# Causal masks of a small attention from spare rows of the strips, triangle products inside blocks of 32 tokens, and the Newton steps of the norms on GpSimd

### What does this kernel compute?

```python
h = concat([tokenise(x), txt], axis=1)                    # (16, 114, 256)
h = h + attention(layernorm(h))
h = h + experts(layernorm(h))                             # 8 experts, routed by weight

# attention, B = 16, T = 114, C = 256, 16 heads of 16, latent width 128
c_kv = x @ W_dkv.T
q = (x @ W_dq.T @ W_uq.T).reshape(B, T, nh, hs)
q_lat = einsum('bqhd,hdl->bhql', q, k_eff)
attn = einsum('bhql,bkl->bhqk', q_lat, c_kv) / sqrt(hs)
attn = where(tril(ones((T, T))), attn, -inf)              # the causal mask
attn = softmax(attn, axis=-1)
y = einsum('bhql,hld->bqhd', einsum('bhqk,bkl->bhql', attn, c_kv), v_eff)
```

### Which lines change?

The two 114x114 masks go. Scores: a bank is now opened by a product of `later` with `keys` over the 32 rows of a strip; three rows of it put a large negative number on every key that lies in a later block of 32 tokens than the query. Transposed scores: those rows are put into `mdiag` and the former tile of ones, so that the product of the maxima opens the bank and masks later blocks as well. In both forms `triangles` then adds the mask inside the four diagonal blocks, by 16 products of 32 rows and 128 columns (4 blocks x 4 strips; 72 columns in the last block). `keys` and `later` are built on GpSimd, transposed on TensorE and copied by ScalarE at the start.

Besides, the Newton steps of eight norm chains go to GpSimd (`scales`), with seeds from VectorE (`seeds`); the chains of the first tile and tokens and that of the last eight images before the experts stay on VectorE. The normalisation ahead of the experts comes one image later. The scores of images 0 and 1 and the transposed scores of image 0 come before the last embedding tile and the latents and projections of the second pair. The filler tile shrinks. Semaphores are renamed.

```diff
+BLOCKED = 1.0e38
+BLOCKS = 4
...
-        causal = sb(upto_attention, "causal", [T, T], BF16)
-        causal_t = sb(upto_attention, "causal_t", [T, T], BF16)
+        causal = sb(upto_attention, "causal", [128, STRIP], BF16)
+        causal_t = sb(upto_attention, "causal_t", [128, STRIP], BF16)
+        unit = sb(upto_attention, "unit", [128, 7 * STRIP], BF16)
+        later = sb(upto_attention, "later", [128, T], F32R)
         column = sb(upto_attention, "column", [128, 2 * PT + 6])
-        ones_r = sb(upto_attention, "ones_r", [128, T], F32R)
+        keys = sb(upto_attention, "keys", [128, T], F32R)
...
+        CHAINS = ((1, 3), (3, 6), (Z_COL[2], Z_COL[3]), (Z_COL[3], Z_COL[4] + 1), (H_COL[9], Z_COL[5] + 1),
+                  (0, 4), (H_COL[12], NCOL), (4, 8))
+        THIRD = (5, 7)
+
+        def chain_columns(k):
+
+            first, last = CHAINS[k]
+            w = TW if k < 2 else T
+            arrays = (mv3, rstd3, offset3, nt3) if k in THIRD else (mv, rstd, offset, nt)
+            return (w, slice(first, last)) + arrays
+
...
+            pool.memset(unit[:, :], 0.0).then_inc(unit_set, 1)
+            blocks = Steps(pool, blocks_set)
+            blocks(pool.memset(keys_raw[:, :], 0.0))
+            blocks.then(pool.memset(later_raw[:, :], 0.0))
+            blocks.then(pool.memset(by_strip(keys_raw[:, :])[:, :, 0:NB], 1.0))
+            for r in range(BLOCKS - 1):
+                at = NB * (r + 1)
+                first = STRIP * (r + 1)
+                blocks.then(pool.memset(by_strip(keys_raw[first:min(first + STRIP, T), :])[:, :, NB:at + NB], BLOCKED))
+                blocks.then(pool.memset(by_strip(later_raw[0:first, :])[:, :, at:at + 1], -1.0))
             pool.memset(attw_h[:, AQ:AW].bitcast(F32), 0.0).then_inc(pads_set, 1)
             pool.memset(attw_l[:, AQ:AW].bitcast(F32), 0.0).then_inc(pads_set, 1)
 
+            scaling = Steps(pool, pool_step)
+
+            def scales(k):
+
+                w, at, _, r, o, newton = chain_columns(k)
+                v, yy, t = newton[0:w, 0, at], r[0:w, at], newton[0:w, 1, at]
+                pool.wait_ge(seeds_ready, k + 1)
+                for _ in range(3):
+                    scaling.then(pool.tensor_tensor(t, yy, yy, ALU.mult))
+                    scaling.then(pool.tensor_tensor(t, t, v, ALU.mult))
+                    scaling.then(pool.tensor_scalar(t, t, -0.5, 1.5, ALU.mult, ALU.add))
+                    scaling.then(pool.tensor_tensor(yy, yy, t, ALU.mult))
+                pool.tensor_tensor(o[0:w, at], o[0:w, at], yy, ALU.mult).then_inc(scales_ready, 1)
+
+            scales(0)
...
-            patch_scales(1, 3, 1)
+
...
             embeddings(1)
-            patch_scales(4, 2, 2)
+            scales(1)
+            scales(2)
             embeddings(2)
-            embeddings(3)
...
+                if n == 1:
+                    scales(3)
+                if n == 2:
+                    embeddings(3)
+                    embeddings(4)
+                if n == 3:
+                    scales(4)
+                if n == 4:
+                    embeddings(5)
+                if n == 5:
+                    scales(5)
+                if n == 6:
+                    scales(6)
+                if n == 9:
+                    scales(7)
...
+            act.wait_ge(ident_ready, 3)
+            act.wait_ge(unit_set, 1)
+            for i in range(NB):
+                act.copy(unit[strip(i), 3 * STRIP:4 * STRIP], ident[strip(i), strip(i)]).then_inc(unit_set, 1)
+                act.copy(causal[strip(i), :], triangle[0][strip(i), strip(i)]).then_inc(unit_set, 1)
+                act.copy(causal_t[strip(i), :], triangle[1][strip(i), strip(i)]).then_inc(unit_set, 1)
...
+            act.wait_ge(blocks_ps, 1)
+            act.copy(keys[:, :], trans[:, 0:T]).then_inc(blocks_ready, 1)
+            act.copy(later[:, :], trans[:, T:2 * T]).then_inc(blocks_ready, 1)
...
+                if n == 0:
+                    normalised(1)
+                    embeddings_normalised(2)
+                    exponentials(0)
+                    high_x(1)
+                    high_latents(1)
+                if n in (6, 8, 10, 12):
+                    if n in (6, 10):
+                        act.wait_ge(scales_ready, 6 if n == 6 else 8)
+                    x2_norm(n // 2 - 3)
...
-            def patch_seeds(first, n):
-
-                at = slice(P_COL[first], P_COL[first] + n)
+            def seeds(k):
+
+                w, at, m, r, o, newton = chain_columns(k)
                 step.join()
...
+                step(dve.tensor_scalar(o[0:w, at], one_col(m[0:w, at, 0:1]), -1.0, None, ALU.mult))
+                step.then(dve.tensor_scalar(newton[0:w, 0, at], one_col(m[0:w, at, 1:2]), EPS, None, ALU.add))
+                dve.tensor_scalar(r[0:w, at].bitcast(I32), newton[0:w, 0, at].bitcast(I32), -0.5, RSQRT_SEED,
+                                  ALU.mult, ALU.add).then_inc(seeds_ready, 1)
 
...
             low_x(0)
-            patch_moments(4)
             patch_moments(5)
-            patch_seeds(4, 2)
+            seeds(1)
+            embedded(2)
+            embedding_moments(2)
             low_latents(0)
-            embedded(3)
-            embedding_moments(3)
+            tokens_in(1)
+            token_moments(3, 6)
+            seeds(2)
             qk_out(0, 1)
...
-            dve.memset(mx[:, :], 0.0).then_inc(tiles_set, 1)
+            step.then(dve.memset(mx[:, :], 0.0))
+            for r in range(BLOCKS - 1):
+                at = NB * (r + 1)
+                dve.memset(by_strip(mx[0:STRIP * (r + 1), :])[:, :, at:at + NB], 1.0).then_inc(tiles_set, 1)
             qk_out(0, 3)
-            tokens_in(1)
-            token_moments(3, 6)
-            norm_chain(Z_COL[2], Z_COL[3] + 1)
-            dve.sem_inc(ln_ready, 1)
-            dve.sem_inc(ln2_ready, 2)
+            embedded(3)
+            embedding_moments(3)
+            dve.wait_ge(tiles_set, 4 + BLOCKS - 1)
+            maximum(0)
             embedded(4)
-            embedded(5)
-            low_x(1)
+            maxima_out(0)
             embedding_moments(4)
-            embedding_moments(5)
-            low_latents(1)
...
+                if n in (6, 8, 10, 12):
+                    if n in (6, 10):
+                        dve.wait_ge(scales_ready, 6 if n == 6 else 8)
+                    x2_norm(n // 2 - 3)
...
+                if n == 1:
                     tokens_in(2)
                     dve.wait_ge(text_in[1], 16)
                     token_moments(6, 9)
-                if n == 1:
-                    norm_chain(H_COL[6], Z_COL[4] + 1)
-                    dve.sem_inc(ln_ready, 1)
-                    dve.sem_inc(ln2_ready, 1)
-                if n == 2:
+                    seeds(3)
+                if n == 3:
                     tokens_in(3)
                     token_moments(9, 12)
-                if n == 3:
-                    norm_chain(H_COL[9], Z_COL[5] + 1)
-                    dve.sem_inc(ln_ready, 1)
-                    dve.sem_inc(ln2_ready, 1)
+                    seeds(4)
                 if n in (5, 9):
-                    third_norm(n - 5, 4)
-                if n in (5, 7, 9, 11):
-                    x2_norm(n // 2 - 2)
+                    third_aggregates(n - 5, 4)
+                    seeds(5 if n == 5 else 7)
                 if n == 6:
                     token_moments(12, NI)
-                if n == 7:
-                    norm_chain(H_COL[12], NCOL)
-                    dve.sem_inc(ln_ready, 1)
+                    seeds(6)
...
+            pe.wait_ge(blocks_set, 3 + 2 * (BLOCKS - 1))
+            pe.transpose(trans[:, 0:T], keys_raw[:, :], ident[0:T, 0:T])
+            pe.transpose(trans[:, T:2 * T], later_raw[:, :], ident[0:T, 0:T]).then_inc(blocks_ps, 1)
...
-            def masks(mask, i):
-                pe.matmul(bank(i)[0:T, 0:TC], ident_b[0:T, 0:T], mask[:, :].unsqueeze(1).to_broadcast([T, NB, T]),
-                          start=True, stop=False, skip_group_check=True)
+            def triangles(mask):
+
+                for a in range(BLOCKS):
+                    w = min(STRIP, T - STRIP * a)
+                    for i in range(NB):
+                        pe.matmul(bank(i)[0:T, 0:TC].rearrange("p (j k) -> p j k", j=NB)[:, :, STRIP * a:STRIP * a + w],
+                                  unit[strip(i), (BLOCKS - 1 - a) * STRIP:(BLOCKS - 1 - a) * STRIP + T],
+                                  mask[strip(i), 0:w].unsqueeze(1).to_broadcast([STRIP, NB, w]),
+                                  start=False, stop=False, skip_group_check=True)
 
...
-                        masks(causal, i)
+                        pe.matmul(bank(i)[0:T, 0:TC], later[strip(i), :], keys[strip(i), :].unsqueeze(1).to_broadcast([STRIP, NB, T]),
+                                  start=True, stop=False, skip_group_check=True)
+                triangles(causal)
...
-                        masks(causal_t, i)
```

(139 more changed lines are left out.)

34 lines of the change are left out of this document (7 added, 27 removed).

### What did one profiled run look like?

The page is one execution under the profiler, slowest core; times in us unless marked ns, Lnnn a source line. Parts: engine busy times, 40 slices in busy tenths (PEclk is TensorE's granted clock), DMA queues, the critical chain, the costliest instruction groups (busy, mean ns, idle before and its releaser), DMA issues.

```text
span 480.0 us, 9042 instructions
## 1 busy us (share of the span) xinstructions
PE 429.7 (90%) x3579; PEld 365.6 (76%) x3579; DVE 261.3 (54%) x621; ACT 184.2 (38%) x312; POOL 135.1 (28%) x155
## 2 busy tenths in 40 slices
PE   3969688899888899868899999999999999999994
PEld 2758457677666778547789998999999999999993
DVE  2657655665756756552857842647435344453433
ACT  4222324454634546224377333642323233332330
POOL 3233220223031210403463331322323223232230
PEclk9997879999989999979999999999999999999999
DMA  7730020002020020202123021211022110122101
GB/s 214 203 105 9 20 66 4 1 11 71 1 68 1 3 68 3 68 1 44 35 89 103 22 40 21 68 31 39 17 46 56 43 41 22 37 46 54 40 1 40
DMA packets 12439, 22.22 MB, mean 46 GB/s; under 512 B 1939, under 2 KB 10559, under 8 KB 12268
## 3 DMA queue, kind: packets, MB, share of 16 engines
q1 hardware_dynamic: 12396, 21.63, 17.1%
HBM read 19.09 MB, written 1.93 MB: 44 GB/s over the span
## 4 chain that ended last, share of the span: by engine, by line
PE 75%; DVE 11%; issue 6%; ACT 4%; DMA 2%; POOL 1%; POOLq 0%; DVEq 0%; SPq 0%; ACTq 0%
PE ring L85 11%; PE ring L87 11%; PE ring L86 11%; PE ring L1347 6%; PE ring L1351 5%; PE proj_a L85 4%; PE proj_a L87 3%; PE proj_a L86 3%; PE trans L85 3%; PE trans L87 3%; PE trans L86 3%; PE psY L1412 3%; PE ring L1271 2%; DVE mx L951 2%; DMA wproj<-in_W_proj 2%
## 5 line engine op out<-in xcount | busy, mean ns | idle before, releaser
L588 POOL TENSOR_TENSOR hf<-sg,wu 128x456 f32<-128x456 f32 x64 | 74.7, 1171 | 154.4 <-DVE wu L1159 113.7
L85 PE MATMUL ring<-x2h,expert_w_hi 128*128 128x456 f32 x256 | 94.5, 369 | 2.1 <-DVE wu L1159 2.1
L87 PE MATMUL ring<-x2l,expert_w_hi 128*128 128x456 f32 x256 | 94.6, 369 | 0.0
L86 PE MATMUL ring<-x2h,expert_w_lo 128*128 128x456 f32 x256 | 94.5, 369 | 0.0
L1159 DVE TENSOR_TENSOR wu<-ring,wb 128x456 f32<-128x456 f32 x64 | 40.1, 632 | 86.0 <-PE ring L87 72.3
L775 ACT ACTIVATE sg<-ring 128x456 f32<-128x456 f32 x64 | 35.3, 552 | 108.6 <-PE ring L87 108.3
L1166 DVE TENSOR_TENSOR hl<-hf,hh 128x456 fp32r<-128x456 f32 x64 | 52.8, 834 | 23.0 <-ACT hh L782 21.9
L85 PEld LDWEIGHTS ring<-x2h,expert_w_hi 128*128 128x128 f32 x256 | 48.0, 188 | 7.6 <-issue 2.5
L86 PEld LDWEIGHTS ring<-x2h,expert_w_lo 128*128 128x128 f32 x256 | 48.1, 188 | 5.0
L87 PEld LDWEIGHTS ring<-x2l,expert_w_hi 128*128 128x128 f32 x256 | 48.0, 188 | 4.8
L782 ACT CAST hh<-hf 128x456 fp32r<-128x456 f32 x64 | 36.2, 572 | 35.8 <-POOL hf L588 35.8
(11 more groups left out here) (213 smaller groups left out, 757.3 us busy)
## 6 DMA issues: line engine op xcount, KB each, us to landing
wb<-routing_rows SPq DMA_DIRECT2D x32, 228.0 KB, 3.2
stage<-in_expert_weights SPq DMA_DIRECT2D x8, 768.0 KB, 4.5
praw<-in_patches SPq DMA_DIRECT2D x5, 324.0 KB
out_tokens<-res SPq DMA_DIRECT2D x4, 384.0 KB
h<-in_txt SPq DMA_DIRECT2D x2, 616.0 KB
raw<-in_attn_weights SPq DMA_DIRECT2D x1, 1024.0 KB, 14.7
wproj<-in_W_proj SPq DMA_DIRECT2D x1, 768.0 KB, 7.7
h<-emb SPq DMA_DIRECT2D x16, 36.0 KB
```

The lines of the kernel that those rows point to most:

```text
L85: pe.matmul(out, whi, xhi, start=first, stop=False)
L86: pe.matmul(out, wlo, xhi, start=False, stop=False)
L87: return pe.matmul(out, whi, xlo, start=False, stop=last)
L588: pool.tensor_tensor(hf[m][:, :], sg[m][:, :], wu[m][:, :], ALU.mult).then_inc(hf_ready, 1)
```

### How long did it take before?

| | |
|---|---|
| profiled execution | 481.76 us, span 480.0 us |
| PE (TensorE matmul) busy | 429.7 us, 90% |
| PEld (TensorE weight loads) busy | 365.6 us, 76% |
| DVE (VectorE) busy | 261.3 us, 54% |
| ACT (ScalarE) busy | 184.2 us, 38% |
| POOL (GpSimd) busy | 135.1 us, 28% |
| chain that ended last, by engine | PE 75%, DVE 11%, issue 6%, ACT 4%, DMA 2%, POOL 1% |
| L1351, masks | 128 products (64 of each form), of one form 17.0 us busy |
| L1347, score products | 1024 records, 37.4 us busy |
| stretch 0 to 60 us | PE busy 42.78 us |
| stretch 80 to 200 us | PE busy 106.33 us, DVE busy 77.84 us |

### Did it help?

The edit cost 0.95% of the run time.

The changed kernel is slower: 489.65 us (median of 20 runs, 482.94 to 494.84) against 481.43 us before, a ratio of 1.0095 with a 95% interval of 1.0059 to 1.0131. The ratio is of the faster runs alone, while the profiled execution, 493.0 us, is one of the slower ones, so its waits need not be as long in the others.

The account below looks back on a forecast made before the run. The prediction took TensorE to bound the attention, its gaps being waits for VectorE and ScalarE. Masks, norm chains and start at 4 us each gave 481.4 - 12 = 469.4 us; it predicted 469.5 us, range 461 to 477 us.

Parts of the forecast that it names:

- An image saves about 0.4 us of TensorE, 6 us in all, 4 of them on the path: Attention masks: 1.74 us an image goes, 0.45 us for maxima and about 0.9 us for triangles come back; 4 us counted.
- The triangles cost 60 ns each: Attention's 32 triangles an image: 60 instead of 28 ns adds 16 us, giving about 485 us; slower overall had chance 0.09.
- Norm chains leave VectorE, 4 us gained; GpSimd has room at 28% busy: Attention: four or five 2.3 us norm chains leave VectorE, one keeping TensorE waiting 1.11 us; GpSimd takes them; 4 us counted.
- The scores ahead of the second pair's work: 4 us: Start: image 0's scores, formerly at 59.69 us, come earlier and fill waits like TensorE's 2.69 us for VectorE's embedding; 4 us.

### Why was the prediction wrong?

**Main cause.** The masks gained and the new order lost more. With the new masks alone the kernel took 474.17 us, 0.981 of the time before; the whole change took 489.65 us, 1.0095. So the order that came with the masks costs 13.7 us, to about 3 us. The main cause is work put in line behind other work on engines that go by program order: the Newton steps of the norms on GpSimd behind its 3.4 us splits of the expert weights, and the load of the second expert's weights on SyncE behind the tokens of an embedding tile that is now finished later. With both put right, and nothing else, the changed kernel took 478.32 us, 0.9897, which is 9.5 us back. The 4.2 us that are left show at one image, whose period between row maxima is 14.66 us instead of 10.52 us. There VectorE still waits 3.06 us for a norm chain on GpSimd, and the normalisation ahead of the experts, which was moved one image later, then takes 3.52 us instead of 0.41 us. This last part is read from the periods; no run repaired it together with the other two.

**"An image saves about 0.4 us of TensorE, 6 us in all, 4 of them on the path": right in direction, wrong in both sizes.** The triangles were put at about 28 ns each, scaled from products in fp32 although they are bf16. In the trace sixteen take 0.20 us, 12 ns each, and the four products that open the banks 0.30 us, not 0.45 us. So opening the banks with mask and maxima takes 0.50 us in each form, 1.00 us an image, instead of 2.19 us: 1.2 us saved an image, about 19 us in all. The masks alone brought 7.5 us by the medians (481.63 to 474.17 us), 9.1 us by the ratio. TensorE's saving was three times what was counted, but less than half of it reached the time, where two thirds were counted; the two errors partly cancel.

**"The triangles cost 60 ns each" as the way to a slower kernel: wrong mechanism.** The outcome, slower, came about with triangles at 12 ns. The prediction looked for the risk in the new products and not in the reordering.

**"Norm chains leave VectorE, 4 us gained; GpSimd has room at 28% busy": this is the step that failed.** A mean share says nothing of what stands ahead in the queue. From 60 to 220 us GpSimd was busy for 31.27 us in the kernel before, and more than half of that were five splits of 3.42 to 3.47 us; three of the chains were placed right behind one. ScalarE then waited 3.71 us at one image and VectorE 6.47 us at another; TensorE was idle for 3.82 and 5.57 us. A chain also takes longer there: thirteen steps of 0.28 us, 3.5 us, against 2.3 us on VectorE, which does a Newton step in three instructions where GpSimd has four. With the chains ahead of the splits, 4.6 us came back (482.68 us). Even the kernel with both queues put right earned little by the chains' move: from image 2's row maxima to image 10's it took 73.95 us, with the new masks alone 74.88 us, a gain of 0.9 us. The Trainium skill, page "TensorE: Matmul & The Clock Gate", section "Architectural detail: the array is 16× 32×32, not 1× 128×128", says that ScalarE and VectorE take their instructions in strict FIFO order; the trace agrees, ScalarE's 3.71 us wait for one norm held the work behind it.

**Not seen at all: the load.** GpSimd finishes tile 3's tokens in its loop over the images now, at 92.6 us, and the load of the second expert's weights stood behind their copies on SyncE: it left at 94.9 us instead of 65.5 us, ScalarE waited 3.04 us for it and TensorE 3.55 us. With the load alone put ahead of those copies it left at 72.15 us, and the kernel took 484.28 us, 3.1 us less by the ratios; the other 7 us or so of the delay are the first split, which ends later too.

**Not seen either: VectorE blocked by GpSimd.** The normalisation ahead of the experts was moved one image later, behind the point at which GpSimd begins a split. When the chain came early enough for it to run there, VectorE's instruction took 3.51 us instead of 0.42 us and ended with the split. That is one reason why giving five chains back to VectorE gained nothing (487.67 us): the blocked instruction cost 2.8 us there, as with that normalisation also put back the image's period fell from 13.29 to 10.52 us (483.09 us). The others are the periods of images 2, 4 and 7, longer by 2.2, 3.0 and 2.4 us than with the chains on GpSimd: there VectorE does the statistics and the chain in one image, and at image 4 the late load comes on top. The Trainium skill, page "SBUF — State Buffer", section "Who interferes with whom", says that a tensor_scalar on VectorE can take a port pair shared with GpSimd, and that the pair is an exclusive lock for a whole instruction; the trace agrees, 3.51 and 3.19 us beside a split of 3.45 us, while a statistics instruction beside the same split took its usual 0.43 us.

**"The scores ahead of the second pair's work: 4 us": not seen in the traces.** Image 0's scores began 10.7 us earlier, but image 2's row maxima only 0.8 us: the projections of the second pair only moved behind, and TensorE waited 2.32 and 1.43 us for VectorE's maxima in between. In seven traces with the new start these maxima begin at 71.66 to 78.01 us, in two with the old one at 75.78 and 77.64 us, so what the start is worth stays open to some us. It isn't the cause of the loss: with the chains of the later images, the normalisation and the load as before and the new start kept, the kernel took 477.49 us. The 3.3 us above 474.17 us lie in later images.

**The clock added to it.** TensorE's granted clock was 0.83 of full speed from 50 to 150 us, where it was 0.90 and 0.97 before. The engine came back from its gaps at the lower of its two levels (1.2 GHz instead of 2.4 GHz): the granted clock was 1.00 ahead of the 5.57 us gap and 0.50 in the 3 us behind it, where a projection's products took 0.42 us each instead of 0.28 us. With the masks alone the two stretches are at 0.90 and 0.97 again. What the clock costs apart from the gaps was not measured.

### What carries over to other kernels?

When work moves to an engine "with room", look at what stands ahead of it in that engine's program order and at who waits for it in theirs; a long instruction in front can cost its full length, here 3.4 us. When a step moves later, follow everything queued behind it, down to loads on SyncE that have nothing to do with it. And time a change of several parts by its parts: here a gain of 1.9% was hidden under a loss of 2.9%.

### What was not expected of the hardware?

- Products of 32 rows and 128 bf16 columns (72 in the last four) on four strips in turn, each with its own weights, start 12 ns apart (sixteen in 0.20 us). The sixteen fp32 score products of 114 columns, two records each, take 0.82 us, 51 ns a product.
- VectorE's normalisation ahead of the experts (x2n, 114x256) took 3.51, 3.52 and 3.19 us in three kernels in which it began beside GpSimd's 3.45 us split, 0.40 to 0.42 us otherwise.
- A dependent step of a few elements repeats every 0.28 us on GpSimd and every 0.20 us on VectorE.
